# Attention with a routed expert layer on one core: load order, first-tile copies, scatter order, load buffers and batch sizes

**Trace summary.** The page is one execution under the profiler, slowest core; times in us unless marked ns, Lnnn a source line. Parts: engine busy times, 40 slices in busy tenths (PEclk is TensorE's granted clock), DMA queues, the critical chain, the costliest instruction groups (busy, mean ns, idle before and its releaser), DMA issues.

```text
span 771.6 us, 26338 instructions
## 1 busy us (share of the span) xinstructions
PE 616.9 (80%) x10193; PEld 441.7 (57%) x10193; DVE 484.6 (63%) x1462; ACT 381.5 (49%) x918; POOL 346.3 (45%) x358
## 2 busy tenths in 40 slices
PE   4798898888887889677874298888898888884885
PEld 2465555555555555344543187777787877773332
DVE  6465766656664568336656477677767667672674
ACT  3465554555644556234421165655564655652475
POOL 9200034243332433543356236465655556555564
PEclk9999998999997899788856599999999999998899
DMA  6756666676665676463311667666666666651685
GB/s 107 135 123 118 120 143 131 161 137 134 134 122 124 132 127 138 102 121 103 83 34 39 190 230 238 207 225 219 236 216 223 225 214 235 218 206 38 203 250 177
DMA packets 125954, 121.90 MB, mean 158 GB/s; under 512 B 46002, under 2 KB 104437, under 8 KB 125831
## 3 DMA queue, kind: packets, MB, share of 16 engines
q1 hardware_dynamic: 115726, 102.28, 51.2%
q0 software_dynamic: 8640, 17.06, 7.3%
q10 hardware_dynamic: 1464, 0.87, 0.5%
HBM read 40.68 MB, written 28.12 MB: 89 GB/s over the span
## 4 chain that ended last, share of the span: by engine, by line
PE 44%; SPq 21%; issue 14%; another core or an unknown queue 9%; DVE 6%; DMA 3%; POOL 3%; ACT 1%; ACTq 0%; DVEq 0%; POOLq 0%
PE pT L1140 10%; PE pO L1158 8%; SPq L503 6%; PE pS L1130 6%; SPq L506 5%; SPq L499 5%; PE pS L1146 4%; SPq L496 4%; PE pC L1095 3%; PE pM L1169 3%; PE pC L1085 2%; PE pC L1088 2%; PE pM L1167 1%; PE pO L1249 1%
## 5 line engine op out<-in xcount | busy, mean ns | idle before, releaser
L601 POOL DMA_INDIRECT zs<-E,dst x142 | 148.1, 1043 | 131.1 <-ACT E L730 98.7
L580 POOL DMA_INDIRECT xs<-Y,pos x128 | 124.9, 976 | 158.5 <-PE pS L1130 117.1
L676 ACT COPY PT<-pT 128x512 f32<-128x512 f32 x128 | 74.9, 586 | 118.1 <-PE pT L1140 103.8
L1249 PE MATMUL pO<-area 128*128 128x128 f16 x1704 | 116.9, 219 | 16.5 <-issue 15.9
L1249 PEld LDWEIGHTS pO<-area 128*128 128x128 f16 x1704 | 101.7, 98 | 24.6 <-issue 23.5
L828 DVE TENSOR_REDUCE nmax<-pS 128x8 bf16<-128x512 f32 x128 | 87.5, 685 | 30.9 <-PE pS L1130 25.1
L1158 PEld LDWEIGHTS pO<-VB,PT 128*32 128x32 f32 x4096 | 57.1, 117 | 82.0 <-issue 79.0
L1158 PE MATMUL pO<-VB,PT 128*32 128x18 f32 x4096 | 76.5, 192 | 28.2 <-issue 27.3
L1140 PE MATMUL pT<-ident,E 128*128 128x128 f32 x512 | 94.8, 313 | 0.1
L1036 DVE SCALAR_TENSOR_TENSOR area<-VB,area 128x1024 f16<-128x1024 f32 x71 | 87.0, 1225 | 2.4
L682 ACT ACTIVATE E<-pS 128x512 f32<-128x512 f32 x128 | 77.0, 602 | 11.9 <-PE pS L1146 7.9
(11 more groups left out here) (182 smaller groups left out, 1046.4 us busy)
## 6 DMA issues: line engine op xcount, KB each, us to landing
area<-wall SPq DMA_DIRECT2D x71, 546.0 KB
E<-xs SPq DMA_DIRECT2D x71, 132.0 KB
VB<-vwin SPq DMA_DIRECT2D x64, 144.0 KB
area<-zs SPq DMA_DIRECT2D x16, 512.0 KB, 4.3
Q<-q_nat SPq DMA_DIRECT2D x48, 128.0 KB
area<-k_nat SPq DMA_DIRECT2D x93, 64.0 KB
vwin<-v_nat SPq DMA_DIRECT2D x32, 144.0 KB
xT<-xT_in_dram SPq DMA_DIRECT2D x16, 256.0 KB
```

The costliest lines, as they stand in the source:

```text
L580: nc.gpsimd.indirect_dma_start(xs, bass.IndirectOffsetOnAxis(ap=pos[:, c, t:t + 1], axis=0), Y[:, t, 0:ROW], None).then_inc(rows_out[t % B ...
L601: nc.gpsimd.indirect_dma_start(zs, bass.IndirectOffsetOnAxis(ap=dst[:, u, n:n + 1], axis=0), zrow[:, v, n, :], None, bounds_check=TOPK * T ...
L1249: last = nc.tensor.matmul(o, hp[:, v, c, n * P:(n + 1) * P], wts2[:, part, c, :], start=False, stop=(c == FC - 1 and part == 0 and hp is Hl))
```

**Timings so far.**

| what | value |
|---|---|
| time, median of 3 runs | 779.67 us (778.79 to 780.84) |
| profiled execution, its own time | 773.37 us, span 771.6 us |
| TensorE busy, share of the span | 616.9 us, 80% |
| VectorE, ScalarE, GpSimd busy | 63%, 49%, 45% |
| start to first scores | 22.04 us |
| TensorE busy, 150 to 360 us (attention) | 175.45 of 210 us, granted clock 0.89 |
| TensorE busy, 360 to 410 us (last tiles) | 38.91 of 50 us, granted clock 0.73 |
| TensorE busy, 440 to 700 us (experts) | 224.43 of 260 us, granted clock 0.99 |
| TensorE busy, 722 to 735 us (combine) | 12.64 of 13 us, granted clock 1.00 |
| TensorE busy, 735 to 772 us (combine) | 26.60 of 37 us, DMA share 0.70 |

**Computes.**

```python
q, k, v = (split_heads(x @ W + b) for W, b in ((Wq, bq), (Wk, bk), (Wv, bv)))
allowed = (j <= i) & (i - j < 32)
attn = softmax(where(allowed, (q @ k.T) / sqrt(8), -1e30))
x = layernorm(x + (attn @ v) @ Wo + bo)
logits = xf @ gate_w                        # xf: 8192 tokens x 128, 8 experts
top_w, top_idx = top_k(logits, 2)           # top_w = softmax(top_w)
h = gelu(xf @ w1[e] + b1[e])                # 128 -> 512
y = h @ w2[e] + b2[e]                       # 512 -> 128
x = layernorm(x + sum_of_two(top_w * y))
```

**Modification.** Seven things are done, all in the order or the amount of transfers and of small operations; what is computed stays. SP spreads queries before it loads the next x, and gathers the first half of the values before it spreads the second. For quad 0, the rows of tile 0 of KM and Q4 are copied by transfers of their own, with semaphores km_first and q4_first, for which tile 0 waits. GpSimd issues the scatters of a step ahead of its roots. The combine phase has six load buffers for four. All batches have four tiles from the first on (the last four keep two), each with its choices spread over four steps until the last six; with that a batch of four is dispatched in steps t0+11 to t0+14. VectorE makes the bias parts ahead of the low part of the keys' split in step 0, and takes four of the mask copies that GpSimd had.

```diff
--- before.py
+++ after.py
@@ -34,7 +34,7 @@
 FIRST, LAST = -QT, TILES + 5
 PIECE_QUAD = [0, 1, 2, 3, 4, 5, 5, 6, 7, 8, 9, 9, 10, 11, 12, 13]
 SPLIT_STEP = [QT * q + 10 + 2 * (q in PIECE_QUAD[:k]) for k, q in enumerate(PIECE_QUAD)]
-BATCH_SIZES = [8] * 5 + [4] * 4 + [2] * 4
+BATCH_SIZES = [4] * 14 + [2] * 4
 URGENT, QUICK = 4, 6
 BATCH_START = [sum(BATCH_SIZES[:k]) for k in range(len(BATCH_SIZES))]
 BATCHES = list(zip(BATCH_START, BATCH_SIZES))
@@ -58,7 +58,7 @@
 WBUFS, XBUFS, DBUFS, ZROWS, HBUFS = 5, 4, 6, 3, 3
 LAG_H, LAG_Z, LAG_O = 2, 4, 5
 CHUNKS = TILES // CH
-ZBUFS, YBUFS, MBUFS, ZA = 4, 3, 3, 2
+ZBUFS, YBUFS, MBUFS, ZA = 6, 3, 3, 2
 T_TOK, T_BASE, T_REV, T_SLOT = 0, TILES, TILES + NE, TILES + 2 * NE
 TAB_W = T_SLOT + 2 * SLOTS
 
@@ -102,7 +102,7 @@
 
     if k >= len(BATCHES) - QUICK:
         return 1
-    return 4 if BATCHES[k][1] > 4 else 2
+    return 4
 
 
 def ranked(k):
@@ -251,6 +251,8 @@
         kmask_in = sem("kmask_in")
         qhot_in = sem("qhot_in")
         masks_even = sem("masks_even")
+        km_first = sem("km_first")
+        q4_first = sem("q4_first")
         masks_odd = sem("masks_odd")
         masks_odd_pool = sem("masks_odd_pool")
         xT_in = [sem(f"xT_in_{n}") for n in range(3)]
@@ -417,19 +419,29 @@
                     reach(sp, k_split, g + 1)
                     sp.wait_ge(km_zero[g % 2], 1)
                     reach(sp, scores_full, 2 * QT * (g - 1))
+                    if g == 0:
+                        for part, have in enumerate((0, 0, 1)):
+                            r = MR + part * GL * HD
+                            sp.dma_start(KM[r:r + HD, 0, 0, :, WINDOW:WINDOW + P], k_nat[0:GH * HD, 0, have, 0:P]).then_inc(km_first, 16)
+                    c = 0 if g else P
                     for part, have in enumerate((0, 0, 1)):
                         for l in range(1 if g == 0 else GL):
                             r = MR + part * GL * HD + l * HD
-                            sp.dma_start(KM[r:r + HD, g % 2, l, :, WINDOW:],
-                                         k_nat[l * GH * HD:(l + 1) * GH * HD, g % 2, have, :]).then_inc(km_in[g % 2], 16)
+                            sp.dma_start(KM[r:r + HD, g % 2, l, :, WINDOW + c:],
+                                         k_nat[l * GH * HD:(l + 1) * GH * HD, g % 2, have, c:]).then_inc(km_in[g % 2], 16)
 
             def spread_q(g):
                 if 0 <= g < QUADS:
                     reach(sp, q_split, g + 1)
                     reach(sp, scores_full, 2 * QT * (g - 1))
+                    if g == 0:
+                        for part, have in enumerate((0, 1, 0)):
+                            r = MR + part * GL * HD
+                            sp.dma_start(Q4[r:r + GL * HD, 0, :, 0:P], q_nat[:, 0, have, 0:P]).then_inc(q4_first, 16)
+                    c = 0 if g else P
                     for part, have in enumerate((0, 1, 0)):
                         r = MR + part * GL * HD
-                        sp.dma_start(Q4[r:r + GL * HD, g % 2, :, :], q_nat[:, g % 2, have, :]).then_inc(q4_in[g % 2], 16)
+                        sp.dma_start(Q4[r:r + GL * HD, g % 2, :, c:], q_nat[:, g % 2, have, c:]).then_inc(q4_in[g % 2], 16)
 
             def spread_v(g, h):
                 if 0 <= g < QUADS:
@@ -454,22 +466,22 @@
                 sp.dma_start(vwin[p, 0:WINDOW, :], padrow[0:WINDOW, :, :].rearrange("t n c -> t (n c)")[:, 0:2 * VC]).then_inc(vpad_out, 16)
             spread_k(0)
             spread_q(0)
-            load_x(1)
             sp.wait_ge(vpad_out, 32)
             sp.wait_ge(vb_zero, 1)
             spread_v(0, 0)
+            load_x(1)
+            gather_v(0, 0)
             spread_v(0, 1)
-            gather_v(0, 0)
             gather_v(0, 1)
             for g in range(QUADS):
                 spread_k(g + 1)
                 if g:
                     gather_v(g, 1)
-                load_x(g + 2)
                 spread_q(g + 1)
                 spread_v(g + 1, 0)
+                load_x(g + 2)
+                gather_v(g + 1, 0)
                 spread_v(g + 1, 1)
-                gather_v(g + 1, 0)
                 for k, quad in enumerate(PIECE_QUAD):
                     if quad == g:
                         e, n = k // 2, k % 2
@@ -560,9 +572,10 @@
                 nc.gpsimd.tensor_copy(*hot_groups(1, gh, gh + 1)).then_inc(masks_odd_pool, 1)
                 pool.wait_ge(masks_odd_pool, gh + 1)
             pool.wait_ge(kmask_in, 16)
-            for h in range(H // 2, H):
+            for n in range(4):
+                h = H - 4 + n
                 nc.gpsimd.tensor_copy(*mask_heads(1, h, h + 1)).then_inc(masks_odd_pool, 1)
-                pool.wait_ge(masks_odd_pool, GH + h - H // 2 + 1)
+                pool.wait_ge(masks_odd_pool, GH + n + 1)
 
             def root_of(k):
                 t0, size = BATCHES[k]
@@ -580,15 +593,20 @@
                     nc.gpsimd.indirect_dma_start(xs, bass.IndirectOffsetOnAxis(ap=pos[:, c, t:t + 1], axis=0),
                                                  Y[:, t, 0:ROW], None).then_inc(rows_out[t % BODY], 16)
 
-            for s in range(LAST):
-                for k, (t0, size) in enumerate(BATCHES):
+            def roots(s):
+                for k in range(len(BATCHES)):
                     if ready(k) == s:
                         root_of(k)
+
+            for s in range(LAST):
+                if not live(s):
+                    roots(s)
                 for k, (t0, size) in enumerate(BATCHES):
                     for n in range(size):
                         if ranked(k) + 1 + n == s:
                             dispatch(t0 + n, k, s)
-            
+                if live(s):
+                    roots(s)
 
             def scatter(j):
                 if in_steps(j):
@@ -625,14 +643,17 @@
             act.wait_ge(kmask_in, 16)
             nc.scalar.copy(*mask_heads(0, H - 4, H)).then_inc(masks_even, 1)
 
-            def spread_k_upper(g):
-                if 0 <= g < QUADS:
-                    act.wait_ge(k_split, g + 1)
-                    act.wait_ge(km_zero[g % 2], 1)
-                    reach(act, scores_full, 2 * QT * (g - 1))
-                    for part, have in enumerate((0, 0, 1)):
-                        r = MR + part * GL * HD + HD
-                        act.dma_start(KM[r:r + HD, g % 2, 1, :, WINDOW:], k_nat[GH * HD:, g % 2, have, :]).then_inc(km_in[g % 2], 16)
+            def spread_k_upper():
+                act.wait_ge(k_split, 1)
+                act.wait_ge(km_zero[0], 1)
+                for part, have in enumerate((0, 0, 1)):
+                    r = MR + part * GL * HD + HD
+                    act.dma_start(KM[r:r + HD, 0, 1, :, WINDOW:WINDOW + P], k_nat[GH * HD:, 0, have, 0:P]).then_inc(km_first, 16)
+
+            def spread_k_rest():
+                for part, have in enumerate((0, 0, 1)):
+                    r = MR + part * GL * HD + HD
+                    act.dma_start(KM[r:r + HD, 0, 1, :, WINDOW + P:], k_nat[GH * HD:, 0, have, P:]).then_inc(km_in[0], 16)
 
             def split_of(s):
                 g, part = s // QT + 1, s % QT
@@ -702,7 +723,9 @@
                 exps(s, 0)
                 split_of(s)
                 if s == FIRST:
-                    spread_k_upper(0)
+                    spread_k_upper()
+                if s == FIRST + 1:
+                    spread_k_rest()
                 exps(s, 1)
                 split_high(s)
 
@@ -964,6 +987,8 @@
                     if 0 <= n < size:
                         for t in range(t0 + n, t0 + min(size, n + per)):
                             layer_norm(t, k)
+                if s == 0:
+                    bias_parts()
                 split_low(s)
                 if s == FIRST + 1:
                     tables()
@@ -972,9 +997,7 @@
                     dve.wait_ge(qhot_in, 16)
                     nc.vector.tensor_copy(*hot_groups(0, 1, GH)).then_inc(masks_even, 1)
                 if s == FIRST + 2:
-                    nc.vector.tensor_copy(*mask_heads(1, 0, H // 2)).then_inc(masks_odd, 1)
-                if s == 0:
-                    bias_parts()
+                    nc.vector.tensor_copy(*mask_heads(1, 0, H - 4)).then_inc(masks_odd, 1)
                 if s in (31, 34, 39):
                     biases((31, 34, 39).index(s))
 
@@ -1119,9 +1142,13 @@
                         pe.wait_ge(masks_even, 3)
                     if t == QT:
                         pe.wait_ge(masks_odd, 1)
-                        pe.wait_ge(masks_odd_pool, GH + H // 2)
-                    reach(pe, km_in[g % 2], 16 * 3 * GL * (g // 2 + 1))
-                    reach(pe, q4_in[g % 2], 16 * 3 * (g // 2 + 1))
+                        pe.wait_ge(masks_odd_pool, GH + 4)
+                    if t == 0:
+                        pe.wait_ge(km_first, 16 * 3 * GL)
+                        pe.wait_ge(q4_first, 16 * 3)
+                    else:
+                        reach(pe, km_in[g % 2], 16 * 3 * GL * (g // 2 + 1))
```

(1 more changed line is left out.)

**Predicted.** The prediction took TensorE to bound attention, at a pace that depends on the scatters. It summed 2 (start) + 6 (attention) + 1 (combine), about 9 us, to 770.5 us, range 764 to 779.

**After the run.** The changed kernel takes 747.65 us (median of 10 runs, 742.7 to 753.64) against 778.65 us for the one before (10 runs, 772.93 to 781.24). The profiled execution of the changed kernel took 751.01 us, the one of before 773.37 us; the two traces differ by 22 us, so they show most of the gain but not all.

What follows compares the result with a forecast made beforehand.

Steps and rivals of the forecast that it cites:

- the term for attention: Attention stage: changed scatter timing gives back 6 us, half of what remains of 15 us after costs of 2 and 2.
- Two intervals at 23 us would give back 15 us; of the rest I take half.: Attention, last two listed intervals (29.4 and 31.6 us): at 23 us each, 15 us back; after costs, half taken, 6 us.
- Scatters from step 11 instead of 15 cost about 2.: Attention: batches of four start scattering at step 11 instead of 15, which costs about 2 us.
- Step 58 about 2: Attention, late: step 58 becomes double in scatters with fours throughout, costing about 2 us.
- Five more batches of routing stay hidden.: Attention, VectorE: routing five more batches stays hidden, since VectorE is busy 63%.
- 2 to 3 us kept at the start.: Start: 3 us gained on the first scores, 2 to 3 kept with the bias parts out of the way.
- "About 1 us" in the combine phase.: Combine phase, TensorE's only at first: six load buffers should save about 1 us.
- The strongest way to the other side,: Attention: long intervals unrelated to scatters; added routing (five batches at 1.5 us) and earlier scatters leave 783 us; no chance given.

**Why the prediction was wrong.**

The mechanism was right, and its size was not; one part of it was missing. The kernel is 31 us faster, 747.65 us for 778.65; 9 were forecast (2 from the start, 6 from attention, 1 from the combine phase). The step that failed is the term for attention, 6 us: it halved what the scatters' timing gives back, and gave the order of roots and scatters on GpSimd nothing. The runs showed 18.9 us in its place.

- **The main cause, shown.** The batch sizes and the order of roots and scatters on GpSimd together are worth 18.9 us by the medians, within some 7: with both put back the kernel takes 766.6 us instead of 747.65. Both decide how the indirect scatters of GpSimd fall in time. That this timing alone costs is shown: with nothing moved but the scatters of 40 tiles, so that four steps have four of them each instead of two, the kernel takes 756.12 us, 8.5 more. In the kernel before, a root operation waited 4.9 to 5.8 us for a batch's moments ahead of the scatters, and the last batch of eight was dispatched together with the next of four, so that the scatters went out in bursts: of four when a batch of eight was rooted (at 118, 164, 210 and 261 us), of eight at 307 us, and of four again at 330 and 342 us. In the changed kernel no burst is longer than two until 337 us. Under a burst TensorE starves. By the matmul intervals of the trace before, up to 356 us and taken over the 1.26 us from each scatter's start, TensorE is idle 4% of the time under the first scatter of a burst (40 cases), 40% under the second (35), 30% under the third (8) and 47% under the fourth (7); in the changed kernel, up to 337 us, 8% and 40% under the first and second. So the second scatter of a pair costs as well, and a burst costs more because it has more scatters after its first. Within the burst of eight the granted clock fell to 0.50 for 10.2 us (1.2 GHz, the lower of its two levels). Over the attention stage it was 0.89 before and 0.94 after, and of 18 us gained there in the traces 11.3 were less busy time for the same matmuls and 6.7 idle time gone.
- **"Two intervals at 23 us would give back 15 us; of the rest I take half."** Steps 48 to 56 went from 61.0 to 45.0 us in the traces, 16 us, so the whole term was there, and halving it for want of proof was the step that failed first. With the scatters of 40 tiles at their old steps these steps took 57.8 us again, so most of it is the scatters' timing.
- **The missing term.** The forecast gave the scatters' place ahead of the roots nothing, although the trace has the wait: a root waited 5.58 us and eight scatters followed without a break. With the roots alone put first again the kernel takes 754.4 us, 6.7 us more. In the traces steps 16 to 48, for which no gain was forecast, went from 189.1 to 182.3 us. With batches of eight they took 188.6 us with the roots first and 180.1 with the scatters first. That they lose by the bursts is read from the timelines; no run held the scatters apart and the roots first.
- **"Scatters from step 11 instead of 15 cost about 2."** Right, as far as one pair of traces can tell: with the scatters of 40 tiles four steps later, step 16 was reached 2.2 us sooner. **"Step 58 about 2"** did not come: from the key projection of step 56 to the count of all tiles it was 68.5 us before and 68.1 after, by TensorE's rows. (Steps 61 to 64 are double too, in both kernels.)
- **"Five more batches of routing stay hidden."** Nearly. Two kernels with the same dispatch up to tile 39, one routing eights and one fours, took 754.7 and 756.1 us, and their traces reach step 48 at 280.1 and 283.1 us: 1.5 us by the medians and 3 by the traces, within what one execution differs from the next.
- **"2 to 3 us kept at the start."** About right, by another way. The first scores came only 0.9 us earlier (21.12 for 22.04 us), not 3, for the first queries are issued no sooner (14.03 us for 13.79). With the bias parts out of the way step 2 is 3.3 us ahead, and step 8 begins 3.4 us ahead (58.57 for 62.01 us). What keeps the lead is a term that the prediction does not have, SyncE's order in the loop over quads: with the old order there, and all else at the start changed, step 8 begins at 62.07 us.
- **"About 1 us" in the combine phase.** 1.6 us in the two traces (60.8 to 59.2 us).
- **The strongest way to the other side,** that the long intervals have nothing to do with scatters, was refuted by moving the scatters alone.

With the 18.9 us taken off, 11 to 12 us of the 31 remain for the start, SyncE's order and the six buffers. The traces show 3.4 us by step 8, with SyncE's order in the loop in it, and 1.6 in the combine phase. The remaining 6 to 7 us are not assigned, and lie within the noise of the 18.9. The first-tile copies, the mask copies and the six buffers were not put back one by one.

**What to carry to other kernels.**

Indirect scatters from GpSimd beside a TensorE stage with many small matmuls are to be spread: in these runs two at a time with some microseconds between were better than four or eight in a row. They should not stand behind an operation that waits, for what it holds back goes out as a burst. Single scatters were not tried; since it was the second of a pair that TensorE idled under (40% of 1.26 us), they are the next thing to try. When batches of different size follow each other, write down how many scatters fall in each step: the boundary is where two batches overlap. And when a schedule explains where an interval is long, take the term whole and widen the range, rather than halve it: here 15 us were worked out and 16 found.

**What the runs showed of the hardware.**

TensorE slows while GpSimd issues indirect DMAs back to back, with no semaphore between them: under the burst of eight in the kernel before (307.4 to 317.3 us) it takes five matmuls of a weighting, idles for 0.45 to 0.48 us, takes five more, and goes on in small groups with such gaps until 318.7 us. In the changed kernel it is idle 40% of the time under the second scatter of a pair, and 4% at the same places of steps without scatters. The instruction refills of TensorE do not explain it by their own time: the queue "q8 instruction" moves 82 packets of 16 KB in a run, and the one that started at 308.7 us was done at 310.3 and the next ran from 315.7 to 316.8, while the trickle went on between them and after. The Trainium skill, Runtime: NRT & Kernel Launch, Instruction fetch mechanics, says that refills come in 16 KiB blocks and are mostly hidden; the packets agree in size, and whether the next block's refill was asked for late can't be read from these traces. What in the chip lets GpSimd's scatters slow TensorE's issue was not found, and nothing was tried to find it. The effect was looked at in the attention stage alone; the experts' phase has 142 scatters of the same kind, on which nothing was tested.
